# A side chain of two norms and a ranking, rebuilt around TensorE's products

**Profile.** One profiled execution on the slowest core, in us unless ns is written; L12 is line 12 of the kernel. 1 busy time (PEld: TensorE's weight loads), 2 busy tenths in 40 slices (PEclk: granted clock), 3 DMA queues, 4 the chain that ended last, 5 costly groups with the idle time before them and its releaser, 6 DMA issues.

```text
span 307.6 us, 3789 instructions
## 1 busy us (share of the span) xinstructions
PE 258.3 (84%) x908; PEld 127.8 (42%) x908; DVE 194.7 (63%) x354; ACT 168.8 (55%) x355; POOL 176.4 (57%) x183
## 2 busy tenths in 40 slices
PE   8669605996899989999959997888798989999985
PEld 5532102221233333333523333255485656567653
DVE  0674718877879999688885998344347434445411
ACT  2679838653347635367332553278846656665630
POOL 8500039778898868598288980023235777553550
PEclk9999655999599985999958999899989999999999
DMA  7999936323343453244315345000000281311113
GB/s 247 348 305 234 204 121 202 132 67 111 128 139 126 129 159 111 79 144 140 94 59 150 127 139 140 0 20 18 26 28 30 70 241 51 113 34 64 42 45 102
DMA packets 32917, 36.27 MB, mean 118 GB/s; under 512 B 3489, under 2 KB 22433, under 8 KB 32897
## 3 DMA queue, kind: packets, MB, share of 16 engines
q1 hardware_dynamic: 30768, 31.56, 36.0%
q0 software_dynamic: 1984, 4.08, 4.0%
q10 hardware_dynamic: 144, 0.38, 0.4%
HBM read 28.09 MB, written 7.93 MB: 117 GB/s over the span
## 4 chain that ended last, share of the span: by engine, by line
PE 45%; DVE 10%; POOL 5%; issue 4%; ACT 4%; DMA 3%; DVEq 0%; POOLq 0%; ACTq 0%
PE bank L827 32%; DVE h L687 5%; PE bank L1000 5%; PE bank L992 2%; POOL rows_in L354 2%; DVE hc L695 2%; POOL u L336 2%; PE bank L974 1%; PE bank L1011 1%; PE bank L894 1%; PE bank L954 1%; DMA rows<-rows_in 1%; DMA got<-rows_out 1%; PE bank L950 1%; ACT L529 1%
## 5 line engine op out<-in xcount | busy, mean ns | idle before, releaser
L336 POOL TENSOR_TENSOR u<-dtx,Bs 128x512 f32<-128x512 f32 x64 | 80.8, 1280 | 20.0 <-DVE h L687 13.6
L687 DVE TENSOR_TENSOR_SCAN h<-bank,u 128x512 f32<-128x512 f32 x64 | 77.3, 1214 | 13.9 <-POOL u L336 7.7
L501 ACT ACTIVATE bank<-dt,cst,A 128x510 f32<-128x510 f32 x64 | 49.8, 778 | 61.9 <-DVE h L687 61.3
L827 PE MATMUL bank<-hc,ident 128*128 128x512 f32 x128 | 80.7, 718 | 1.4 <-DVE hc L695 0.9
L361 POOL DMA_INDIRECT rows_out<-rows x46 | 44.0, 956 | 56.1 <-ACT rows L579 52.4
L827 PE MATMUL bank<-BC,sel 64*128 64x512 f32 x64 | 35.0, 547 | 27.4 <-DVE hc L695 27.3
L827 PE MATMUL bank<-Wgu,xt 128*128 x92 | 51.0, 637 | 3.2 <-ACT xt L561 1.3
L796 DVE SCALAR_TENSOR_TENSOR th<-th,bank 128x256 f32<-128x256 f32 x46 | 19.3, 420 | 42.2 <-ACT th L567 42.2
L827 PEld LDWEIGHTS bank<-BC,sel 64*128 64x128 f32 x64 | 12.8, 200 | 73.8 <-DVE hc L695 59.5
L567 ACT ACTIVATE th<-bank,cst 128x256 f32<-128x256 f32 x46 | 21.8, 474 | 33.2 <-PE bank L827 33.1
L695 DVE TENSOR_TENSOR hc<-h,bank 128x512 f32<-128x512 f32 x53 | 34.9, 661 | 1.9 <-PE bank L827 1.9
(11 more groups left out here) (136 smaller groups left out, 303.0 us busy)
## 6 DMA issues: line engine op xcount, KB each, us to landing
Bs<-b_rows SPq DMA_DIRECT2D x128, 128.0 KB, 3.0
rows_in<-rows SPq DMA_DIRECT2D x2, 1495.0 KB, 19.5
Wgu<-gate_w SPq DMA_DIRECT2D x1, 2048.0 KB, 10.4
Wgu<-up_w SPq DMA_DIRECT2D x1, 2048.0 KB, 15.9
rows<-rows_in SPq DMA_DIRECT2D x4, 390.0 KB, 5.5
got<-rows_out SPq DMA_DIRECT2D x4, 256.0 KB, 3.0
rows<-rows_in SPq DMA_DIRECT2D x2, 455.0 KB, 6.9
rows_out<-rows POOLq DMA_INDIRECT x46, 2.2
```

The source lines that it names most:

```text
L336: g.tensor_tensor(u[:, k % 3], dtx[:, k // NS, :], Bs[:, k % RING_B], ALU.mult).then_inc(S["u_r"], 1)
L501: a.activation(inner[0], inner[1], ACT.Exp, scale=A[:, s:s + 1], bias=zero).then_inc(S["dA_r"], 1)
L687: v.tensor_tensor_scan(h[:, k % 3], bank[DECAY[k % 2]][:], u[:, k % 3], 0.0, ALU.mult, ALU.add)\
L827: return t.matmul(o, w, r, start=start, stop=stop).then_inc(S[name], 1)
```

**Old kernel.**

- time, median of 3: 311.18 us (311.09 to 312.38)
- the profiled execution's own time: 309.32 us
- span of its trace: 307.6 us
- mean granted clock of TensorE: 0.911
- TensorE busy: 258.3 us (84%)
- VectorE busy: 194.7 us (63%)
- ScalarE busy: 168.8 us (55%)
- GpSimd busy: 176.4 us (57%)

**Task.**

```python
x = x + conv(ln_c(x))                 # 4 images, 128 channels, 256 places; layernorm over channels
t = to_tokens(x)                      # 1024 tokens of 128
t = t + ffn(ln_t(t))                  # layernorm over channels (eps 1e-5), then 16 experts

def conv(x):
    chunks = four_chunks(layernorm(x) * g + b)              # of 32 channels
    ym = mamba(chunks) + skip * chunks                      # selective scan, 16 states, out_proj at its end
    return proj(layernorm(join(ym)) * g + b) + proj_b

def ffn(t):
    top_vals, top_idx = top_k(t @ router.T, 2)
    weights = softmax(top_vals)
    # every token: sum over its 2 experts of weight * (silu(t @ wg) * (t @ wu)) @ wd
```

**Patch.** The first norm's mean is no longer computed: the out projection's weight has its mean over channels taken off (`out_c`), the skip is a product with a centred identity scaled by skip (`skip_c`), and three products accumulate into one bank. The second norm centres by a product with `cen` (identity minus 1/128). Its values go unscaled to the router and to the transposes; its variance is made by products that put one value per token on the partitions, and the 1/std found there scales the logits and the token copies. The ranking adds the two choices of a token first, and has four products with ones over 80 columns and one with `earlier` in place of 8 and 8; tile owners move to a link of their own. The last batch has its own tables, and the second half's rows are sent before tile 6 instead of 10. `got` shares the memory of `dt`.

```diff
-SEND_TILE = 10
+SEND_TILE = 6
-CHAIN_PE = {1: 1, 2: 2, 4: 3, 6: 5, 7: 6, 9: 7, 11: 9, 13: 11}
-CHAIN_ACT = {3: 3, 5: 4, 8: 7, 10: 8, 12: 9}
-CHAIN_DVE = {0: 0, 1: 1, 2: 2, 5: 4, 6: 5, 7: 6, 10: 8, 11: 9, 12: 10, 13: 11}
+CHAIN_PE = {1: 1, 3: 3, 5: 5, 6: 6, 7: 7, 12: 11}
+CHAIN_ACT = {3: 3, 4: 4, 7: 6, 9: 8, 11: 9}
+CHAIN_DVE = {0: 0, 4: 4, 5: 5, 9: 9, 11: 10, 13: 11, 14: 12}
+LAST_PE = {1: 1, 2: 3, 4: 5, 5: 6, 6: 7, 8: 11}
+LAST_ACT = {1: 3, 2: 4, 5: 6, 6: 8, 7: 9}
+LAST_DVE = {0: 0, 2: 4, 4: 5, 6: 9, 7: 10, 8: 11, 9: 12}
...
@@ gpsimd, once at the start
+            g.tensor_scalar(cen[:], ident[:], -1.0 / C, None, ALU.add).then_inc(S["ce_r"], 1)
+            g.tensor_scalar(skip_c[:], cen[:], p("skip"), None, ALU.mult).then_inc(S["sc_r"], 1)
+            for q in range(PAIRS):
+                g.tensor_scalar(out_c[:, q, DI * q:DI * q + DI], p("out"), out_m[:], None, ALU.add).then_inc(S["oc_r"], 1)
+                g.tensor_scalar(out_c[:, q, DI * (1 - q):DI * (1 - q) + DI], ones[:, 0:DI], out_m[:], None, ALU.mult)\
...
@@ scalar, chain
                 if i == 3:
-                    square(hb, cs, HALVES + 2 * b)
+                    act.wait_ge(S["c1_r"], b + 1)
+                    a.activation(sq[:, hb, cs], CHAIN[0], ACT.Square, bias=zero).then_inc(S["sq_r"], 1)
...
-                if i == 7:
-                    square(hb, cs, HALVES + 2 * b + 1)
+                if i == 6:
+                    act.wait_ge(S["c2_r"], b + 1)
+                    a.activation(xm[:, hb, cs], CHAIN[0], ACT.Copy).then_inc(S["x2_r"], 1)
+                    act.wait_ge(S["x2_r"], b + 1)
+                    a.activation(sq[:, hb, cs], xm[:, hb, cs], ACT.Square, bias=zero).then_inc(S["sq_r"], 1)
                 if i == 8:
-                    inverse_std(hb, cs, HALVES + 2 * b + 1, CHAIN[1], eps)
+                    rb = rs[:, PB * b:PB * (b + 1)]
+                    inverse_std(rb, HALVES + 2 * b + 1, CHAIN[1][:, PB * E:PB * E + PB], eps, rb)
...
                 if i == 9:
-                    for j in range(TOP):
-                        a.activation(tok[:, hb, j, bl[0]:bl[-1] + 1, 0:C], CHAIN[1].rearrange("p (b c) -> p b c", c=C), ACT.Copy)\
-                            .then_inc(S["tok_r"], 1)
+                    for i, at in enumerate(bl):
+                        for j in range(TOP):
+                            a.activation(tok[:, hb, j, at, 0:C], CHAIN[0][:, i * P:(i + 1) * P], ACT.Copy,
+                                         scale=rs[:, PB * b + i:PB * b + i + 1]).then_inc(S["tok_r"], 1)
...
@@ vector, chain
-                if i == 1:
-                    v.scalar_tensor_tensor(chk[:, hb, cs], chk[:, hb, cs], p("skip"), CHAIN[0], ALU.mult, ALU.add)\
-                        .then_inc(S["y2_r"], 1)
-                if i == 2:
-                    centre(hb, cs, HALVES + 2 * b, CHAIN[1], chk[:, hb, cs])
                 if i == 4:
-                    scale(hb, cs, HALVES + 2 * b, CHAIN[0])
+                    scale(hb, cs, HALVES + 2 * b, CHAIN[0], sq[:, hb, cs])
...
-                if i == 6:
-                    centre(hb, cs, HALVES + 2 * b + 1, CHAIN[0], X[:, hb, cs])
-                if i == 8:
-                    scale(hb, cs, HALVES + 2 * b + 1, CHAIN[1], "tn_r")
                 if i == 9:
-                    v.tensor_copy(L[hb][:, bs].rearrange("p b e -> p (b e)"), CHAIN[0][:, 0:PB * E]).then_inc(S["L_r"], 1)
+                    dve.wait_ge(S["rstd_r"], HALVES + 2 * b + 2)
+                    v.tensor_tensor(L[hb][:, bs], CHAIN[1][:, 0:PB * E].rearrange("p (b e) -> p b e", e=E),
+                                    rs[:, PB * b:PB * (b + 1)].rearrange("p (b o) -> p b o", o=1).broadcast_to([P, PB, E]),
+                                    ALU.mult).then_inc(S["L_r"], 1)
...
+                    if b % PAIRS == PAIRS - 1:
+                        dve.wait_ge(S["eq_r"], TOP * (b + 1))
+                        v.tensor_tensor(chosen[hb].rearrange("p (b e) -> p b e", e=E), oh[hb][:, 0], oh[hb][:, 1], ALU.add)\
+                            .then_inc(S["ch_r"], 1)
...
+                if i == 12 and b % PAIRS == PAIRS - 1:
+                    own_tiles(hb)
...
@@ tensor, chain
+                    t.matmul(CHAIN[0], skip_c[:], chk[:, hb, cs], start=True, stop=False)
                     for q in range(PAIRS):
-                        mm(CHAIN[0][64 * q:64 * q + 64], p("out"), y[:, b, q * T:(q + 1) * T], "op_r")
-                if i == 2:
-                    mean(CHAIN[1], chk[:, hb, cs])
+                        o = t.matmul(CHAIN[0], out_c[:, q], y[:, b, q * T:(q + 1) * T], start=False, stop=q == PAIRS - 1)
+                    o.then_inc(S["c1_r"], 1)
...
                 if i == 6:
                     pe.wait_ge(S["x1_r"], b + 1)
-                    mean(CHAIN[0], X[:, hb, cs])
+                    mm(CHAIN[0], cen[:], X[:, hb, cs], "c2_r")
                 if i == 7:
-                    variance(hb, cs, HALVES + 2 * b + 1, CHAIN[1], mean_w[:])
-                if i == 9:
-                    pe.wait_ge(S["tn_r"], b + 1)
+                    pe.wait_ge(S["x2_r"], b + 1)
                     for j, at in enumerate(blocks(b)):
-                        o = t.matmul(CHAIN[0][:, j * E:(j + 1) * E], tn[:, hb, at * P:(at + 1) * P], p("router"),
+                        t.matmul(CHAIN[1][:, j * E:(j + 1) * E], xm[:, hb, at * P:(at + 1) * P], p("router"), start=True, stop=True)
+                    for j, at in enumerate(blocks(b)):
+                        o = t.transpose(CHAIN[0][:, j * P:(j + 1) * P], xm[:, hb, at * P:(at + 1) * P], ident[:])
+                    o.then_inc(S["tok_p"], 1)
+                    pe.wait_ge(S["sq_r"], HALVES + 2 * b + 2)
+                    for j, at in enumerate(blocks(b)):
+                        o = t.matmul(CHAIN[1][:, PB * E + j:PB * E + j + 1], sq[:, hb, at * P:(at + 1) * P], mean_w[:, 0:1],
                                      start=True, stop=True)
...
                 if i == 11 and b % PAIRS == PAIRS - 1:
-                    for j in range(TOP):
-                        t.matmul(rank, earlier[:], chosen[hb][:, j], start=j == 0, stop=False)
-                        for d in range(1, BLK):
-                            t.matmul(rank, ones[:], choice[:, hb, j, (BLK - 1 - d) * E:(2 * BLK - 1 - d) * E], start=False,
-                                     stop=j == TOP - 1 and d == BLK - 1)
-                    for j in range(TOP):
-                        for b in range(BLK):
-                            o = t.matmul(bank[5][:, 128:128 + E], ones[:], oh[hb][:, j, b], start=j == 0 and b == 0,
-                                         stop=j == TOP - 1 and b == BLK - 1)
+                    for d in range(1, BLK + 1):
+                        o = t.matmul(bank[5][:, at:at + (BLK + 1) * E], ones[:],
+                                     choice[:, hb, (BLK - d) * E:(2 * BLK + 1 - d) * E], start=d == 1, stop=False)
+                    o = t.matmul(bank[5][:, at:at + BLK * E], earlier[:], chosen[hb], start=False, stop=True)
```

More of the change, by code:

```diff
@@ L150, in build @@
         within = sb("within", [P, TILES, E])
-        choice = sb("choice", [P, HALVES, TOP, (2 * BLK - 1) * E])
+        choice = sb("choice", [P, HALVES, 2 * BLK * E])
         proj_g = sb("proj_g", [P, P])
         proj_c = sb("proj_c", [P, 1])
+        out_c = sb("out_c", [P, PAIRS, P])
+        out_m = sb("out_m", [P, 1])
+        skip_c = sb("skip_c", [P, P])
+        cen = sb("cen", [P, P])
+        rs = sb("rs", [P, HALVES * BLK])
         skip_D = sb("skip_D", [P, P])
@@ L161, in build @@
         rows = [sb("rows0", [P, TILES, ROW]), sb("rows1", [P, TILES, ROW])]
-        got = sb("got", [P, PAIRS, TOP * PB, C])
         raw_b = rows[0].rearrange("p a c -> p (a c)")[2 * NS:4 * NS, 0:GROUPS * N].rearrange("p (g n) -> p g n", n=N)
@@ L167, in build @@
         L = [chk[:, hb, 0:BLK * E].rearrange("p (b e) -> p b e", e=E) for hb in range(HALVES)]
-        chosen = [choice[:, hb, :, (BLK - 1) * E:] for hb in range(HALVES)]
-        oh = [chosen[hb].rearrange("p j (b e) -> p j b e", e=E) for hb in range(HALVES)]
+        oh = [chk[:, hb, BLK * E:3 * BLK * E].rearrange("p (j b e) -> p j b e", j=TOP, e=E) for hb in range(HALVES)]
+        chosen = [choice[:, hb, BLK * E:] for hb in range(HALVES)]
         over = route[:, 0:E * BLK].rearrange("p (e k) -> p e k", k=BLK)
@@ L175, in build @@
         owner_f = route[:, 336:336 + TILES]
-        tn = xm
         dtr = rows[0].rearrange("p a c -> p (a c)")[0:DTK, 0:GROUPS * N].rearrange("p (g n) -> p g n", n=N)
         lr = y
+        got = dt[:, 0:PAIRS].rearrange("p i (a c) -> p i a c", c=C)
         lw = dtx
@@ L188, in build @@
                  "var_r ln_r rstd_r norm_r chk_r xi_r z_r tap0_r conv_r xc_r zs_r bc_r dtraw_r dtr_r dtp_r bch_r bcl_r "
-                 "abs_r lz_r lw_r lq_r lp_r sq1_r sq2_r aff_r ls_r lt_r dt_r dtx_r edge_r pC raw_r dA_r u_r scan_r hc_r hp_r Cs_r red_r y_r pg_r pc_p pc_r sD_r op_r y2_r "
```

(105 more changed lines are left out.)

1 line of the change is left out of this document (removed).

**Effect.** The edit saved 3.6% of the run time.

| | before | after |
|---|---|---|
| time, median of 4 runs on one chip | 311.13 us | 297.96 us |
| ratio, 95% interval | | 0.964 (0.957 to 0.970) |
| profiled execution's own time, span | 309.32, 307.6 us | 297.53, 295.8 us |

The account below looks back on a forecast made before the run. Scan stage: VectorE, GpSimd and TensorE near full, waiting in order; expert stage: TensorE the limit, ScalarE close. 311.2 - 3 (ranking) - 2 (norms) - 2 (expert stage) gives about 304 us, range 299 to 309.5.

Parts of the forecast that it names:

- The ranking of the first half: Scan stage: fewer ranking products (3.7 to about 1.2 us) and owners moved later save about 3 us, perhaps 1 more.
- the tile owners: Scan stage, first half: about 1.1 us of the 3.0 us on VectorE moves one step later, within the 3 us saving.
- The norms in the scan stage: Per batch VectorE loses two subtractions, skip addition and second scaling: about 1.7 us, 5 over three batches, 2 counted.
- The stall that the forecast set against the saving: Scan stage: TensorE waits inside one step for ScalarE's copy and square; a reason to count only 2 of 5 us.
- TensorE's clock: "perhaps 1 us more": Scan stage, around the first half's ranking: perhaps 1 us more saved if TensorE's low-clock stretch shrinks.
- The expert stage: 2 us: Slots after the scan: ranking saves about 2 us of TensorE, second half's rows come sooner; 2 us counted in all.
- What was read as a danger: Expert stage: table loads stall TensorE at two or three packed links, some 2 us each; slower case 314 us, chance 0.10.

**Why the prediction was right or wrong.**

The direction was right and the size too small: 304 us (299 to 309.5) was forecast, and 297.96 us measured, 1 us below the range. In the scan stage, from its first to its last step, the forecast counted 5 us and the traces show 6.4; in the expert stage it counted 2 and they show 6.0, in the slots up to 22. So the term that was mis-sized is the expert stage's.

**The main cause.** Of the 11.8 us between the traces, 6.4 lie in the scan stage and 6.0 in the first 22 slots of the expert stage. In the scan stage 3.7 of the 6.4 lie in the 16 steps with the first batch's chain, and there the cause is the shorter chain, not TensorE's clock: with the old links they took 33.5 us in three kernels, at granted clocks of 0.89, 0.96 and 0.99, and in the changed kernel 29.8; with the old first norm put back alone 32.9, with the old second norm alone 31.4. Another 3.0 lie in the six steps with the first half's ranking. In the expert stage the cause is the packed slots together with the new links, and neither by itself: the stretch is 52.3 us before, 51.5 with the old links packed, 53.3 with the new links on the other batches' table, and 46.3 with both. Of the new links it is the short ranking that counts there: with the old ranking put back alone the stretch is 49.7, with either old norm 46.5 or 46.6. The four parts (ranking, table, first and second norm) put back one at a time cost 7.9, 7.3, 5.9 and 8.8 us by the medians, 29.9 in all for a change worth 13.2, and 4.0, 5.8, 4.2 and 7.1 by the ratios, 21.0 for 11.3. So the parts can't be added: what one costs alone includes what it does to the others.

**The ranking of the first half: 3 us, perhaps 4 with the clock.** Right in size, partly by luck. The products fell from 3.7 to 1.3 us, the turning of ranks into places on VectorE from 3.0 to 2.0, and steps 46 to 52 from 19.6 to 16.6 us. But the tile owners, whose "about 1.1 us" were to move one step later, were wrong as a saving: they took 1.25 us before and last 5.0 in the later step, since they run beside GpSimd. And 1.7 of the 3.0 us came without any new ranking in the kernel before, when products that nobody reads filled TensorE's idle time in these steps. With the old ranking and the owners put back these steps took 1.0 us more and the whole scan stage 2.6.

**The norms in the scan stage: 5 us of VectorE's work, 2 counted.** The work did fall, by 4.6 us, and VectorE idled 7.0 us less, but its instructions lasted 5.0 us longer in all beside GpSimd. In the 16 steps of the first batch's chain, where no ranking is in the way, the gain of 3.7 us is 1.6 of work, 1.5 of such lengthening and 0.6 of waits. The forecast priced a link at its duration, and left out both its wait and what GpSimd does beside it. The skip addition shows the wait: it held up VectorE for 6.6 us in three batches, since it stood behind TensorE's out projection in the queue, and for 4.5 with TensorE's idle time filled. The stall that the forecast set against the saving, TensorE waiting inside one step for ScalarE's copy and square, did not outweigh it: with the old second norm, which has no such step, the scan stage is 7.2 us longer.

**TensorE's clock: "perhaps 1 us more".** Roughly right as a side effect. In the kernel before, with idle time of TensorE filled at two steps and no link removed, the granted clock over the scan stage rose from 0.87 to 0.93 and the stage lost 2.5 us of 143.6; the changed kernel reached 137.3 us at 0.89.

**The expert stage: 2 us.** The term was mis-sized by 4 us. The forecast credited the ranking and the earlier rows. The ranking is 3.3 us here, with the old one put back. The wait for rows at slot 22 was 1.2 us over a slot without a stop before, and some 1.6 with the last batch on the other batches' table. What was read as a danger, links packed into nine slots that stall TensorE on the table loads, did not come: the stops with table loads did not multiply (4.81 and 4.81 us before, 4.28 and 4.41 after), and of the other links only one left a step of over 2.6 us. On the other batches' table seven steps of the first 22 slots take over 3.3 us; in the changed kernel two.

**What stays open.** Why packing pays 7.0 us with the new links and 0.8 with the old was not taken apart beyond the ranking. How steps 46 to 52 divide between the ranking itself and TensorE's clock is bounded by the filled kernel alone. With one norm put back the rest of the scan stage's loss is not divided between the waits of VectorE, the lower clock and links that moved to other steps: with the old first norm the owners, a step later, took 6.8 us instead of 5.0. A changed kernel with the owners at a step without GpSimd products was not run.

**What to carry to other kernels.**

A side operation in an in-order queue costs its duration, its wait for the engine that feeds it (6.6 us here for three skip additions of 0.48) and what a neighbour adds to it; read all three from the profile before pricing its removal. Where a side chain must cross a pipeline that it stops anyway, crowd its links into the stopped slots rather than spread them, and keep the longest link short: neither paid more than 0.8 us without the other here, and both 6.0. Before moving a small VectorE operation to another step, look at what GpSimd does in that step.

**What the runs showed of the hardware.**

VectorE's small operations on SBUF lasted longer where a GpSimd product ran beside them. In the changed kernel the tile owners' comparison took 1.56 us in the scan stage and 0.54 in the expert stage, without a product beside it; the conversion of 23 elements took 2.84 and 0.18. The conversion ended within 0.1 us of the second of two GpSimd products that followed each other, and a step later, with the old first norm, within 0.1 us of the third of three, after 4.05 us. Such overhang is 8.5 us of the changed kernel's scan stage by the ledger. The Trainium skill, page "SBUF — State Buffer", section "Who interferes with whom", states that a VectorE instruction with two SBUF inputs contends with a GpSimd instruction that reads SBUF; that copies, casts and tensor_scalar operations can, under conditions on their operands, enter modes that contend too; and that in those modes whoever issues first keeps the ports for the whole instruction and the other fully blocks. The trace agrees in both forms, with the numbers above, and goes further in one point: VectorE's conversion also waited through products that began after it. No run here took the contention by itself.

TensorE's granted clock differed between executions of the same program: the last six matmul instructions of the scan stage took 4.76 us in the changed kernel's trace, at a granted clock of 0.70 from 183 to 191 us, and 2.86 us in that of the changed kernel with the last batch on the other batches' table, at 0.97 from 184 to 190.5 us. The two have the same program up to there.
